# A third PSUM bank and third buffers for the shared expert's front tiles, and a later, re-ordered epilogue of the last batch

**Profiler page.** One profiled execution on the slowest core, in us unless ns is written; L12 is line 12 of the kernel. 1 busy time (PEld: TensorE's weight loads), 2 busy tenths in 40 slices (PEclk: granted clock), 3 DMA queues, 4 the chain that ended last, 5 costly groups with the idle time before them and its releaser, 6 DMA issues.

```text
span 1079.2 us, 28015 instructions
## 1 busy us (share of the span) xinstructions
PE 993.5 (92%) x7534; PEld 792.8 (73%) x7535; DVE 812.5 (75%) x2622; ACT 735.7 (68%) x1859; POOL 753.5 (70%) x677
## 2 busy tenths in 40 slices
PE   8999999999999999888898999999999999999982
PEld 4546555555565654457888899999999999999871
DVE  8786878788888887757866677777777777777596
ACT  4567676666667665665445578888888888888545
POOL 4234458888888888877653677777777777777576
PEclk9899999999999999999999999999999999999986
DMA  6634254655555555457678878778787887888793
GB/s 184 179 104 119 71 158 139 190 154 182 156 178 166 171 154 190 142 193 237 199 239 223 209 127 132 133 132 133 130 136 130 135 133 132 134 135 174 191 383 129
DMA packets 134405, 176.28 MB, mean 163 GB/s; under 512 B 19328, under 2 KB 111536, under 8 KB 134064
## 3 DMA queue, kind: packets, MB, share of 16 engines
q1 hardware_dynamic: 88016, 105.83, 33.0%
q0 software_dynamic: 39024, 54.29, 28.6%
q10 hardware_dynamic: 7280, 15.11, 4.4%
HBM read 73.68 MB, written 78.17 MB: 141 GB/s over the span
## 4 chain that ended last, share of the span: by engine, by line
PE 59%; DVE 16%; issue 8%; POOL 6%; ACT 6%; DMA 4%; ACTq 0%; POOLq 0%; SPq 0%; DVEq 0%
PE psum L1105 14%; PE psum L829 10%; PE psum L874 5%; PE psum L1132 5%; PE psum L862 4%; PE psum L843 4%; DVE rowmax L1608 4%; PE psum L1135 3%; PE psum L1088 3%; ACT probs L1228 2%; DMA z_d<-y_sb,tokens 2%; POOL x_d L2235 2%; PE psum L1118 2%; PE psum L849 2%; POOL z_d L2235 2%
## 5 line engine op out<-in xcount | busy, mean ns | idle before, releaser
L1228 ACT ACTIVATE probs<-psum 128x512 f32<-128x512 f32 (+2 forms) x384 | 186.4, 530 | 116.5 <-PE psum L862 113.8
L1608 DVE TENSOR_REDUCE rowmax<-psum 128x1 f32<-128x512 f32 (+3 forms) x352 | 211.8, 632 | 52.8 <-PE psum L849 50.5
L2163 POOL DMA_INDIRECT xs_d<-x1p,index x192 | 206.2, 1074 | 56.4 <-issue 38.5
L1105 PE MATMUL psum<-we_hi_lo,xb_hi 128*128 x828 | 207.3, 332 | 0.2 <-issue 0.2
L2235 POOL DMA_INDIRECT x_d<-y_sb,tokens x69 | 108.3, 1570 | 53.7 <-issue 31.0
L1958 DVE TENSOR_TENSOR hb<-psum,hb 128x176 f32<-128x176 f32 x207 | 70.6, 341 | 98.9 <-ACT hb L1405 95.5
L2075 POOL TENSOR_SCALAR_AFFINE_SELECT probs<-probs 128x512 f32<-128x512 f32 x128 | 87.6, 684 | 77.4 <-ACT probs L1228 75.2
L1105 PEld LDWEIGHTS psum<-we_hi_lo,xb_hi 128*128 128x128 f32 x828 | 137.9, 189 | 2.3 <-issue 0.3
L2235 POOL DMA_INDIRECT z_d<-y_sb,tokens x69 | 108.0, 1565 | 40.8 <-issue 25.4
L843 PE MATMUL psum<-stack_k,stack_q 96*128 96x256 bf16 (+3 forms) x512 | 128.6, 309 | 8.2 <-DVE rowmax L1608 2.5
L1105 PE MATMUL psum<-we_hi_lo,xb_lo 128*128 x414 | 134.1, 324 | 0.0
(11 more groups left out here) (227 smaller groups left out, 2594.9 us busy)
## 6 DMA issues: line engine op xcount, KB each, us to landing
xb<-xs_d SPq DMA_DIRECT2D x207, 138.0 KB
stack_q<-q_h SPq DMA_DIRECT2D x48, 128.0 KB
stack_k<-k_h SPq DMA_DIRECT2D x45, 128.0 KB
w_raw<-in_we SPq DMA_DIRECT2D x9, 608.0 KB, 4.5
xT_raw<-in_xT SPq DMA_DIRECT2D x9, 512.0 KB, 4.5
stack_q<-q_m SPq DMA_DIRECT2D x32, 128.0 KB
stack_k<-k_m SPq DMA_DIRECT2D x32, 128.0 KB
x_res<-in_x SPq DMA_DIRECT2D x8, 512.0 KB, 4.3
```

The lines of the kernel that those rows point to most:

```text
L1105: last = nc.tensor.matmul(uv, (xb_hi, xb_lo)[a][k % 2][:, d, :], w_flat[:, bass.ds(at + b * W_COLS + d * UP, UP)], start=False, stop=d == ...
L1228: nc.scalar.activation(probs[kt][:, heads[0]:heads[0] + n, :], st[f % ST_BANKS][:, 0:n * width].rearrange("p (h t) -> p h t", h=n), ACT.Ex ...
L1608: nc.vector.reduce_max(rowmax[gpar][:, heads[0]:heads[0] + n, qt], src, AX.X).then_inc(sm_free, 1)
L2163: nc.gpsimd.indirect_dma_start(out=xs_d[:, :], out_offset=bass.IndirectOffsetOnAxis(ap=index[tp][:, n:n + 1], axis=0), in_=x1p[tp][:, n // ...
```

**Timings so far.**

| | before |
|---|---|
| median of 3 runs | 1080.83 us (1078.14 to 1081.47) |
| profiled execution | 1080.94 us, span 1079.2 us |
| mean granted TensorE clock | 0.977 |
| busy: TensorE / VectorE / ScalarE / GpSimd | 92% / 75% / 68% / 70% |
| of 490 to 570 us (80 us): TensorE busy | 67.09 us |
| granted clock in 490-500, 510-520, 540-550 us | 0.86, 0.83, 0.92 |

**Computes.**

```
x: 8 x 512 x 256, float32
x1 = layernorm(x + attention(x))            # 16 heads, causal
probs = softmax(x1 @ gate_w.T); idx = top_k(probs + gate_b, 6)   # of 16 experts
y = sum over the 6 chosen experts e of
      probs[e] * ((silu(x1 @ W1e.T + B1e) * (x1 @ W3e.T + B3e)) @ W2e.T + B2e)   # width 176
z = silu(x1 @ ws1.T + bs1) * (x1 @ ws3.T + bs3) @ ws2.T + bs2    # shared expert, width 352
out = layernorm(x1 + y + z)
```

**Patch.** For tiles in front of the loop the PSUM banks, hidden, h_hi and h_lo go in turns of three (deep_of) in place of two (bank_of), and TensorE's down product is that of tile T-3 in place of T-2; all waits on the reuse of a buffer are by three tiles. The third buffers lie where expert 13's weights come later. In the last batch's epilogue the transposes of the normalized rows, the router, the ranks and the tables come one tile later. VectorE normalizes at tile 6 and takes the router's first steps at tile 9 ahead of its weight split, and chooses the experts ahead of its gating of tile 10. Two weight splits move by a tile (4 to 3, 16 to 17). The table full_steps is dropped and step is overwritten in its place, which the longer GAP2 makes up for.

```diff
@@ -58,6 +58,8 @@
 HT_TOK = HALF * P
 HALVES = T_ALL // HT_TOK
 HC1 = 10
+DEEP = 3
+PART_ROOM = 13
 T1 = ST * HC1
 T_SH = ST * HALVES
 EPS = 1e-5
@@ -160,15 +162,15 @@
 
 ROWS_TILE = 1
 FIRST_W_AT = {(0, 4): 0, (1, 0): 1, (1, 4): 2, (2, 0): 3, (2, 6): 4, (3, 2): 5}
-EPILOGUE_AT = {2: ("t0", "t1"), 4: ("p0", "p1"), 6: ("x0", "x1"), 8: ("r",), 10: ("d",)}
-NORMALIZE_TILE, SOFTMAX_TILE, STORE_X1_TILE, RANK_TILE = 5, 9, 8, 10
+EPILOGUE_AT = {2: ("t0", "t1"), 4: ("p0", "p1"), 7: ("x0", "x1"), 9: ("r",), 11: ("d",)}
+NORMALIZE_TILE, SOFTMAX_TILE, STORE_X1_TILE, RANK_TILE = 6, 10, 9, 11
 SCATTERS_UP_TO_INVERSE = 9
-TABLE_TILES = (11, 12, 14)
+TABLE_TILES = (12, 13, 15)
 PADS_FROM = 14
 SCATTERS_FROM = 12
 W_ITEMS = ST + E
 W_ORDER = (0, 1, 14, 2, 3, 4, 5, 6, 7, 8, 9, 10, 11, 12, 13, 15)
-W_ITEM_AT = {2: 6, 4: 7, 6: 8, 9: 9, 12: 10, 14: 11, 16: 12, 18: 13, 20: 14}
+W_ITEM_AT = {2: 6, 3: 7, 6: 8, 9: 9, 12: 10, 14: 11, 17: 12, 18: 13, 20: 14}
 W_LOAD_AT = {13: 12, 15: 13, 17: 14}
 W_FRONT, W_ON_SP = max(W_ITEM_AT.values()) + 1, min(W_LOAD_AT.values())
 LATE_W = W_ITEMS - W_FRONT
@@ -195,7 +197,7 @@
 CLEARED, CONSTS = 11, 14
 Y_PIECES = B - 1
 Y_ROWS = P * -(-(T_ALL + P) // (P * Y_PIECES))
-GAP, GAP2 = 352, 3160
+GAP, GAP2 = 352, 3672
 
 
 def fills_of(g, s):
@@ -347,7 +349,6 @@
         top_place = sa("top_place", [P, QT, 8])
         pad_rows = sa("pad_rows", [1, E], i32)
         block_no = sa("block_no", [P, 2])
-        full_steps = sa("full_steps", [P, E, B * S // P])
         n_blocks = sa("n_blocks", [P, E])
         last_block = sa("last_block", [P, E])
         skip = sa("skip", [P, E])
@@ -391,6 +392,11 @@
         phase_z.close()
         y_sb = [sb(f"y_sb{n}", [P, D]) for n in range(4)]
         xb = [sb(f"xb{n}", [P, PAY]) for n in range(4)]
+        sb("front_room", [P, PART_ROOM * W_E + W_COLS], where=phase_d)
+        hidden.append(sb("hidden2", [P, HT_TOK], where=phase_d))
+        h_hi.append(sb("h_hi2", [P, HT_TOK], f32r, phase_d))
+        h_lo.append(sb("h_lo2", [P, HT_TOK], f32r, phase_d))
+        phase_d.close()
         w_all = sb("we_hi_lo", [P, E, 2, W_COLS], f32r, phase_b)
         w_flat = w_all[:].rearrange("p e n c -> p (e n c)")
         phase_b.close()
@@ -416,7 +422,7 @@
         shared = [psum[:, n, :] for n in (3, 7)]
         shared_late = [psum[:, n, :] for n in (6, 7)]
         PROLOGUE_BANKS = [psum[:, n, :] for n in (2, 0, 1, 3, 6, 7)]
-        uv_ps = [psum[:, n, :] for n in range(2)]
+        uv_ps = [psum[:, n, :] for n in range(DEEP)]
         y_ps = [psum[:, 4 + n, :] for n in range(2)]
         xt_ps = [psum[:, n, :] for n in (2, 6)]
         ht_ps = [psum[:, n, :] for n in (3, 7)]
@@ -606,6 +612,9 @@
         def blocks_of(last):
             return LAST_BLOCKS if last else UNROLL
 
+        def deep_of(T):
+            return T % DEEP if T < T1 else bank_of(T)
+
         def bank_of(T):
 
             return (T + (T >= T1)) % 2
@@ -1038,7 +1047,7 @@
 
             def shared_up(T):
 
-                t, hc, n = T % ST, T // ST, bank_of(T)
+                t, hc, n = T % ST, T // ST, deep_of(T)
                 if T < ST:
                     pe.wait_ge(wt_lo, t + 1)
                 if T1 <= T < T1 + ST:
@@ -1047,8 +1056,10 @@
                     pe.wait_ge(x1T_lo_done, hc + 1)
                 if T in (T1, T1 + 1):
                     pe.wait_ge(hb_done, BLOCKS - 1 + T - T1)
-                elif T >= 2:
+                elif T >= T1:
                     pe.wait_ge(hidden_done, T - 1)
+                elif T >= DEEP:
+                    pe.wait_ge(hidden_done, T - DEEP + 1)
                 src = x1T_at(hc)
                 for i in range(2):
                     last = three_pass(uv_ps[n][:, i * HT_TOK:(i + 1) * HT_TOK],
@@ -1182,13 +1193,13 @@
             pe.wait_ge(exp_done, SF * NG * B)
             for T in range(T1):
                 shared_up(T)
-                if T >= 2:
-                    shared_down(T - 2)
+                if T >= DEEP:
+                    shared_down(T - DEEP)
                 epilogue(T)
                 if T == TABLE_TILES[2]:
                     block_tables()
-            shared_down(T1 - 2)
-            shared_down(T1 - 1)
+            for T in range(T1 - DEEP, T1):
+                shared_down(T)
 
             expert_nos = tables[:, 2:4, :].rearrange("o q j -> o (q j)")
             pe.wait_ge(bias_step, 8)
@@ -1372,19 +1383,23 @@
 
 
             def silu(T):
-                n = bank_of(T)
+                n = deep_of(T)
                 act.wait_ge(uv_tile_full, T + 1)
-                if T >= 2:
+                if T >= T1:
                     act.wait_ge(h_lo_done, T - 1)
+                elif T >= DEEP:
+                    act.wait_ge(h_lo_done, T - DEEP + 1)
                 nc.scalar.activation(hidden[n][:], uv_ps[n][:, 0:HT_TOK], ACT.Silu,
                                      bias=bias[:, 0, T % ST:T % ST + 1]).then_inc(gated_done, 1)
 
             def high(T):
 
                 act.wait_ge(hidden_done, T + 1)
-                if T >= 2:
+                if T >= T1:
                     act.wait_ge(down_done, T - 1)
-                copy(h_hi[bank_of(T)][:], hidden[bank_of(T)][:]).then_inc(h_hi_done, 1)
+                elif T >= DEEP:
+                    act.wait_ge(down_done, T - DEEP + 1)
+                copy(h_hi[deep_of(T)][:], hidden[deep_of(T)][:]).then_inc(h_hi_done, 1)
 
             def high_x(j0, k, early):
                 act.wait_ge(xt_full, j0 + (k + 1))
@@ -1544,8 +1559,8 @@
                 if T in W_LOAD_AT:
                     load_w(W_LOAD_AT[T])
                 epilogue(T)
-                if T >= 6 and T % ST == 0:
-                    store_z((T - 6) // ST)
+                if T >= 7 and (T - 7) % ST == 0:
+                    store_z((T - 7) // ST)
                 if T == STORE_X1_TILE:
                     store_x1(LAST, LAST % 2)
             high(T1 - 1)
@@ -1862,9 +1877,6 @@
                 if "r" in stages:
                     for part in range(2):
                         route(LAST, LAST % 2, epilogue_fill("r"), part)
-                if t == SOFTMAX_TILE:
-                    for part in range(2, 5):
-                        route(LAST, LAST % 2, epilogue_fill("r"), part)
                 if t == RANK_TILE:
                     rank(LAST, LAST % 2, epilogue_fill("d"))
                 if t == TABLE_TILES[0]:
@@ -2027,17 +2039,24 @@
                 for stage in EPILOGUE_AT.get(T - 1, ()):
                     if stage[0] in "tx":
                         low_t(stage)
+                if T == SOFTMAX_TILE:
+                    for part in range(2, 5):
+                        route(LAST, LAST % 2, epilogue_fill("r"), part)
                 hide(T)
                 if T >= 1:
                     low(T - 1)
+                if T in (NORMALIZE_TILE, SOFTMAX_TILE - 1):
+                    epilogue(T)
                 if split_x1_of(T) is not None:
                     low_x1(split_x1_of(T))
                 if T in W_ITEM_AT:
                     split_w(W_ITEM_AT[T])
-                if T >= 5 and (T - 5) % ST == 0:
-                    shared_out((T - 5) // ST)
-                epilogue(T)
+                if T >= 6 and (T - 6) % ST == 0:
+                    shared_out((T - 6) // ST)
+                if T not in (NORMALIZE_TILE, SOFTMAX_TILE - 1):
+                    epilogue(T)
             low(T1 - 1)
+            shared_out(HC1 - 2)
             shared_out(HC1 - 1)
             for k in range(2):
                 low_x(0, k, True)
```

More of the change, by code:

```diff
@@ L254, in postln_layer @@
     ctx = ExitStack()
-    phase_a = ExitStack()
+    phase_a, phase_d = ExitStack(), ExitStack()
     phase_b, phase_w, phase_z, phase_l, phase_s = ExitStack(), ExitStack(), ExitStack(), ExitStack(), ExitStack()
@@ L400, in postln_layer @@
         X1T_END = [X1T[0], sb("x1T_end", [P, 2, KD, HT_TOK], f32r)]
+        x1T_late = [sb(f"x1T_late{n}", [P, KD, HT_TOK]) for n in range(HALVES - HC1 - 1)]
         fin_x = [sb(f"fin_x{n}", [P, HALF, D]) for n in range(HALVES)]
@@ L403, in postln_layer @@
         fin_y = [sb(f"fin_y{n}", [P, HALF, D]) for n in range(HALVES)]
-        x1T_late = [sb(f"x1T_late{n}", [P, KD, HT_TOK]) for n in range(HALVES - HC1 - 1)]
         fin_stats = sb("fin_stats", [P, HALVES, HALF, 6])
@@ L1763, in expert_rows @@
                 nc.vector.tensor_scalar(pad_rows[:], carry[0:1, :], 1.0, None, ALU.subtract).then_inc(pad_rows_done, 1)
-                nc.vector.tensor_tensor(full_steps[:], carry[:].unsqueeze(2).to_broadcast([P, E, T_ALL // P]), step[:],
+                nc.vector.tensor_tensor(step[:], carry[:].unsqueeze(2).to_broadcast([P, E, T_ALL // P]), step[:],
                                         ALU.is_gt).then_inc(table_step, 1)
                 dve.wait_ge(table_step, 1)
-                nc.vector.reduce_sum(n_blocks[:], full_steps[:], AX.X).then_inc(table_step, 1)
+                nc.vector.reduce_sum(n_blocks[:], step[:], AX.X).then_inc(table_step, 1)
                 dve.wait_ge(table_step, 2)
```

**After the run.** About level: a run takes 0.48% less time than it did.

| | before | after |
|---|---|---|
| median of 10 runs each | 1079.11 us (1074.66 to 1081.47) | 1073.53 us (1071.26 to 1075.91) |
| ratio | | 0.9952, 95% interval 0.9936 to 0.9968 |
| profiled execution | 1080.94 us, span 1079.2 | 1075.46 us, span 1073.7 |
| front stretch: first up product to the loop's first x_lo (xb_lo) | 94.86 us (474.33 to 569.19) | 88.17 us (475.75 to 563.92) |
| behind it, to the end of the span | 510.0 us | 509.8 us |

The kernel is 5.6 us faster by the medians and 5.2 us by the ratio, about half of what was forecast, inside the range. In the two traces all of it lies in the front stretch, which is 6.7 us shorter; attention, which the change leaves alone, ended 1.4 us later in this execution (475.75 against 474.33 us), and the rest took the same time.

The account below looks back on a forecast made before the run. TensorE's gaps and slow matmuls bound the front stretch; 4.5 (h_lo), 1.2 (normalized rows), 3 (experts) and 2.5 us (clock) make 11, less 1 for GpSimd: 1080.8 - 10 = 1070.8 us, range 1066.5 to 1077 us.

Parts of the forecast that it names:

- What bounds the stretch: Shared expert's 30 tiles between attention and expert loop: TensorE sets the pace, losing roughly 15 us to gaps and slow matmuls.
- The h_lo term: TensorE's waits for the hidden tile's low part, front tiles: a third buffer removes 4.5 of 6.2 us.
- The weight split a tile later: Front tiles: a weight still loaded at the same tile, now behind a later split, leaves part of a 1.81 us gap.
- the 1.81 us gap: TensorE idle among the front tiles, followed by 12 matmuls in 2.64 against 1.60 us; forecast to go in part.
- the way to no gain at all: Later split holds ScalarE and VectorE, clock falls, GpSimd's scatters keep the loop's start: 1081 us; within 0.3% 0.11, slower 0.03.
- The epilogue terms: Last batch's epilogue in the front tiles: waits fall 1.2 of 1.5 us for normalized rows, 3 of 3.8 for chosen experts.
- The clock term: Slow matmuls behind long gaps in the front stretch, estimated at 4 us: 2.5 us of the clock gained.
- GpSimd's limit: Last batch's scatters before the loop: their end comes forward by only about 9 us, so 1 us is taken off.

**Why the prediction was right in direction and range, and too high in size.**

The main cause of the measured outcome: TensorE stands idle less between the shared expert's 30 front tiles. Its waits there fell from 13.5 to 9.1 us, the lack of granted clock from 5.1 to 3.4 us, and the stretch from 94.86 to 88.17 us, while all behind it took the same time (510.0 and 509.8 us). The whole kernel is at 0.9952 of its time, 5.2 us less, where the forecast took off 10 us.

- **What bounds the stretch: right.** The forecast said that TensorE's gaps and the slow matmuls behind them set the pace. With the new wait for x1T, the transposed rows that an up product reads, removed as well by two further moves in the order of the splits, the stretch fell further, to 81.7 us.
- **The h_lo term: the step that failed.** The forecast took 4.5 of the 6.2 us of waits for the low part of the hidden tile, since a down product three tiles behind gives it a tile more. All 6.2 us went, but 5.4 us came in their place, for the low part of x1T. The third buffer holds hidden tiles only; the input of the next chunk is still split two tiles ahead of its reader, behind VectorE's gating. Net the term was worth 0.8 us. Most of the new wait came only with both halves of the change together: it was nothing with two buffers and the later epilogue, and 1.9 us with the third buffers and the old epilogue. With that split one tile earlier the wait vanished and the stretch was 82.8 us against 88.2 us; with one weight split moved back by a tile as well, the kernel took 1071.5 us beside 1074.8 us for the change itself on the same chip.
- **The weight split a tile later: seen, but priced at nothing of its own.** The forecast named it as a danger for the 1.81 us gap. It lengthened a gap of the new kind instead: ScalarE, which loads a further weight behind that split, came to its next silu 2.3 us late. With this split alone put back, that gap fell from 2.62 to 0.73 us, the x1T waits from 5.4 to 2.9 us and the stretch from 88.2 to 84.6 us. It is a part of what the forecast gave as the way to no gain at all (1081 us); here it cost a part of the gain.
- **The epilogue terms: right in kind.** For the normalized rows 1.2 us were forecast and 1.5 us measured. For the chosen experts 3 us were forecast and 2.3 us measured (3.8 to 1.5 us), and 0.80 us of the x1T wait follows that one directly. Two waits that the forecast had no term for changed too: that for the first low part of the loop's rows fell from 1.7 to 1.2 us, and that for attention's output rose from 0.3 to 1.0 us.
- **The clock term: too high.** 2.5 us of an estimated 4 us were forecast; 5.1 us were there before, and 1.7 us of them went. As gaps of 1.5 to 2.6 us stayed, so did groups of 12 matmuls at 2.9 and 2.5 us in place of 1.6 us.
- **GpSimd's limit: real, but not here.** The forecast took off 1 us. The change's two traces have 0 and 0.2 us of waits for the scattered rows. With the x1T split a tile earlier and the weight split back in its place there were 2.1 us of them, and a granted clock of 0.72 behind.
- **The parts do not add up.** The third buffers alone gave 1.0005 (0.9983 to 1.0028), the later epilogue and the orders alone 0.9987 (0.9974 to 1.0001), together 0.9952. With two buffers, the choice of experts ahead of the gating only moves the wait to the next h_lo (2.74 us in one piece). With three buffers and the old epilogue TensorE reaches the ranks sooner and waits 5.1 us there. The reading is that each half turns the other's wait into slack; the traces fit it, and in time the gap between the sum and the whole is little more than the intervals.

What stays open: how the 5.2 us divide between the halves. In the traces the epilogue and orders alone shorten the stretch by 4.8 us, but their runs show only 0.13% with an interval that reaches 1; the medians differ by 2.5 us. The change itself, measured a second time, gave 0.9966 (0.9947 to 0.9985), which overlaps the interval of that half. And no run here has the x1T split a tile earlier with the old buffers, so what that move is worth by itself is not known.

**What to carry to other kernels.**

A deeper ring for one tensor gives slack only where everything that its consumer reads is that deep: list what the next product waits for (here hidden tile, chunk input, epilogue step), and place each at least as many tiles ahead as the ring has buffers. A load that waits for a buffer in a compute engine's queue holds up that engine's own work behind it. In an engine that works in order, a small operation with an early deadline belongs ahead of long ones with a late one; one weight split moved by a tile was worth 3.6 us of the stretch in the traces (88.2 to 84.6). Before the gaps are closed, look for who arrives next: here the scattered rows came in just behind.

**What the runs showed of the hardware that was not expected.**

- Gaps far shorter than the 3.81 us of before still come with a lower clock, as the 1.81 us one did: in the kernel after, the groups behind 1.47 and 0.80 us of idle (with 0.4 us of small matmuls between) took 2.93 us, those behind 2.62 us took 2.47 us. It is not fixed by the gap. In a second execution of the same program the same 1.47 and 0.80 us of idle were followed by a group of 1.69 us; and at another place, in these two executions, 1.95 us of idle were followed by a group of 1.69 us and 2.07 us by one of 2.43 us. The clock's two levels are 1.2 and 2.4 GHz by the Trainium skill, TensorE: Matmul & The Clock Gate, What's actually happening; the windows here show only means between them, such as 0.83.
- Attention, the same in all these programs, ended between 473.86 and 476.58 us in the traces, and by 1.9 us apart in two executions of the same program (475.75 and 473.86). The front stretch repeated to 0.1 us in those two. A single profiled time is thus a poor judge of a change of 5 us, and a stretch from one fixed instruction to another a better one.
